# Linear attention rounds in another order on four engines

## The edit

All operations and their shapes stay. Each engine's list for a step gets another order, EVENTS and SLOTS follow it, and waits that named the last event of a list name the event that is last now. On VectorE the convolutions, which were emitted in groups of blocks and taps, are single operations with an event each, and from_state is split from the scaling of the query part. On ScalarE and GpSimd the operations get names, and their order is the list shown at the end of each part. outputs(x) waits only for the two copies that it reads instead of for the last of the four.

```diff
         EVENTS = {
-            "pe_front": "L0 L1 pk0 pk1 pq0 pq1 pv0 pv1 pv2 tkk0 tkk1 kk0 tkq0 tkq1 kk1",
-            "pe_back": "y0 tv0 tv1 z0 y1 tv2 tv3 z1 y2 z2 y3 z3 Y Z d0 s0 o0 e1 d1 g0 s1 o1 g1 e2 d2 g2 s2 o2 e3 g3 d3 o3",
-            "pe_out": "oT0 oT1 oT2 oT3 ou0 ou1",
-            "act_front": "D0 D1 xk0 xk1 xq0 xq1 xv0 xv1 xv2 siluk siluq kd0 kd1 sqq0 sqq1 siluv",
-            "act_back": "irkl irk Y2 TTf dl0 S0 X0 dl1 gs0 dl2 gs1 gs2 dl3 gs3",
-            "act_out": "sx msl rs oe0 oe1 oe2 oe3",
-            "dve_front": "yk0 yk1 yq0 yq1 cc yv0 yv1 yv2 A0 PT0 A1 PT1 eq V",
-            "dve_back": "m0 R0 t0 R1 m1 t1 R2 R3 m2 t2 m3 t3 Ra1 Q1 Sa1 X1 Ra2 Q2 X2 Sa2 Ra3 Q3 X3",
-            "dve_out": "ms og res0 res1",
-            "pool_front": "pad Dm DX kdc T1", "pool_decay": "gM",
+            "pe_front": "pk0 pk1 L1 L0 pq0 pv0 pv1 pq1 tkk0 tkk1 pv2 tkq1 tkq0 kk1 kk0",
+            "pe_back": "y0 z0 tv3 tv0 y1 z1 y2 tv1 tv2 z2 y3 z3 Y Z g0 d0 s0 g1 e1 d1 o0 s1 g3 e2 d2 o1 s2 o2 g2 "
+                "e3 d3 o3",
+            "pe_out": "oT0 oT3 oT1 oT2 ou1 ou0",
+            "act_out": "sx msl rs oe0 oe3 oe1 oe2",
+            "act_front": "xk0 xk1 D1 D0 xq0 xv0 siluk xv1 xq1 kd0 kd1 siluq xv2 sqq1 sqq0 siluv",
+            "act_back": "irkl irk Y2 TTf gs0 dl0 S0 gs1 dl1 gs3 X0 dl2 gs2 dl3",
+            "pool_out": "og1",
+            "pool_front": "pad Dm kdc DX T1",
             "pool_back": "TTd Sd1 Sd2 gtw",
-            "pool_out": "og1"}
+            "pool_ahead": "gM",
+            "dve_back": "m0 t0 m1 R3 R0 t1 m2 R1 t2 m3 t3 R2 Ra1 Q1 Sa1 Ra2 Q2 X1 Sa2 Ra3 Q3 X2 X3",
+            "dve_out": "ms og res1 res0",
+            "dve_front": "ck00 ck01 ck10 ck02 ck11 ck12 cv00 cq00 cv01 cq01 cq02 cq10 cq11 cv10 cq12 cv11 cc cv20 "
+                "A1 PT1 cv21 PT0 A0 cv12 cv02 cv22 V eq"}
         G, nth = {}, {}
         for group, members in EVENTS.items():
...
-        SLOTS = ("L0 0 D0, L1 0 D1, tv0 1 R0, tv1 1 R1, pk0 0 xk0, tv2 1 R2, tv3 1 R3, pk1 0 xk1, pq0 0 xq0, pq1 0 xq1, "
-                 "pv0 0 xv0, pv1 0 xv1, pv2 0 xv2, tkk0 0 kd0, tkk1 0 kd1, oT0 2 oe0, oT1 2 oe1, oT2 2 oe2, oT3 2 oe3, "
-                 "g0 1 gs0, g1 1 gs1, kk0 0 PT0, kk0 0 PT0, g2 1 gs2, tkq0 0 sqq0, g3 1 gs3, tkq1 0 sqq1, "
-                 "kk1 0 PT1, kk1 0 PT1, ou0 2 res0, ou1 2 res1")
+        SLOTS = ("pk0 0 xk0, pk1 0 xk1, L1 0 D1, tv3 1 R3, tv0 1 R0, L0 0 D0, pq0 0 xq0, tv1 1 R1, tv2 1 R2, "
+                 "pv0 0 xv0, oT0 2 oe0, pv1 0 xv1, pq1 0 xq1, g0 1 gs0, tkk0 0 kd0, tkk1 0 kd1, oT3 2 oe3, g1 1 gs1, "
+                 "pv2 0 xv2, tkq1 0 sqq1, g3 1 gs3, oT1 2 oe1, tkq0 0 sqq0, kk1 0 PT1, kk1 0 PT1, oT2 2 oe2, "
+                 "kk0 0 A0, kk0 0 A0, g2 1 gs2, ou1 2 res1, ou0 2 res0")
...

                 if front:
+                    project("pk0", 0)
+                if back:
+                    level_y(0)
+                if front:
+                    project("pk1", 1)
+                if back:
+                    level_z(0)
+                if front:
+                    exponents(1)
+                if back:
+                    tok_v(3)
+                    tok_v(0)
+                    level_y(1)
+                if front:
                     exponents(0)
-                    exponents(1)
-                if back:
-                    level_y(0)
-                    tok_v(0)
+                if back:
+                    level_z(1)
+                if front:
+                    project("pq0", 2)
+                if back:
+                    level_y(2)
                     tok_v(1)
-                    level_z(0)
-                if front:
-                    project("pk0", 0)
-                if back:
-                    level_y(1)
                     tok_v(2)
-                    tok_v(3)
-                    level_z(1)
-                if front:
-                    project("pk1", 1)
-                if back:
-                    level_y(2)
-                if front:
-                    project("pq0", 2)
-                if back:
                     level_z(2)
                 if front:
+                    project("pv0", 4)
+                if back:
+                    level_y(3)
+                if outp:
+                    outputs_T(0)
+                if back:
+                    level_z(3)
+                if front:
+                    project("pv1", 5)
+                if back:
+                    last_y()
+                if front:
                     project("pq1", 3)
                 if back:
-                    level_y(3)
-                if front:
-                    project("pv0", 4)
-                if back:
-                    level_z(3)
-                if front:
-                    project("pv1", 5)
-                if back:
-                    last_y()
-                if front:
-                    project("pv2", 6)
-                if back:
                     last_z()
+                    gates(0)
                 if front:
                     tok_kq("tkk0", 0, 0)
                 if back:
@@ -1306,49 +1313,49 @@
                 if front:
                     tok_kq("tkk1", 1, 0)
                 if outp:
-                    outputs_T(0)
+                    outputs_T(3)
                 if back:
                     outer(0)
+                    gates(1)
+                    from_state(1)
+                if front:
+                    project("pv2", 6)
+                if back:
+                    deltas(1)
+                if front:
+                    tok_kq("tkq1", 1, 1)
+                if back:
+                    inner(0)
+                    outer(1)
+                    gates(3)
                 if outp:
                     outputs_T(1)
                 if back:
-                    inner(0)
-                    from_state(1)
+                    from_state(2)
+                if front:
+                    tok_kq("tkq0", 0, 1)
+                    products(1)
+                if back:
+                    deltas(2)
                 if outp:
                     outputs_T(2)
-                    outputs_T(3)
-                if back:
-                    deltas(1)
-                    gates(0)
-                    outer(1)
+                if back:
                     inner(1)
-                    gates(1)
-                    from_state(2)
+                    outer(2)
                 if front:
                     products(0)
                 if back:
-                    deltas(2)
+                    inner(2)
                     gates(2)
-                    outer(2)
-                    inner(2)
-                if front:
-                    tok_kq("tkq0", 0, 1)
-                if back:
                     from_state(3)
-                    gates(3)
-                if front:
-                    tok_kq("tkq1", 1, 1)
+                if outp:
+                    outputs(1)
                 if back:
                     deltas(3)
-                if front:
-                    products(1)
                 if outp:
                     outputs(0)
                 if back:
                     inner(3)
-                if outp:
-                    outputs(1)
-
...
+                load_exp_ln(act)
+                if outp:
+                    out_squares()
+                if front:
+                    after(act, "cc", i - 1)
+                    spread("xk0", xk, yk, 0, 0)
+                    spread("xk1", xk, yk, 1, 0)
+                if outp:
+                    out_roots()
+                if front:
+                    decays(1)
+                if back:
+                    inverse_norms()
+                if front:
+                    decays(0)
+                    after(act, "eq", i - 1)
+                    spread("xq0", xq, yq, 0, 2)
+                    after(act, "pad", i)
+                    spread("xv0", xv, yv, 0, 4)
+                if outp:
+                    evict_oT(0)
+                if front:
+                    after(act, "ck12", i)
+                    after(act, "e3", i - 2)
+                    silu("siluk", lambda m: kq[i % 2][:, m, :, 0, :, :], yk, 2)
+                    spread("xv1", xv, yv, 1, 4)
+                if back:
+                    lower_right()
+                if front:
+                    spread("xq1", xq, yq, 1, 2)
+                if back:
+                    lower_left()
+                    after(act, "og1", j - 1)
+                    gate(0)
+                    after(act, "o2", j - 1)
+                    evict("d0", "dl0", dl[:, 0, :, :])
+                if front:
+                    keys(0)
+                if back:
+                    first_state()
+                if front:
+                    keys(1)
+                if back:
+                    gate(1)
+                if front:
+                    after(act, "cq12", i)
+                    after(act, "e3", i - 2)
                     silu("siluq", lambda m: kq[i % 2][:, m, :, 1, :, :], yq, 2)
```

(261 more changed lines are left out.)

188 lines of the change are left out of this document (58 added, 130 removed).

## What the kernel has to compute

```python
def _L1_attn_ref(x, ...):
    B, T, D = (2, 128, 256)
    H, DK, DV = (32, 48, 96)
    ...
    def short_conv(x, w):
        K = w.shape[1]
        xp = jnp.pad(x, ((0, 0), (K - 1, 0), (0, 0)))
        out = sum((xp[:, k:k + x.shape[1], :] * w[:, k] for k in range(K)))
        return jax.nn.silu(out)
    ...
        def step(S, inp):
            qt, kt, vt, gt, bt = inp
            S = S * jnp.exp(gt)[..., None, None]
            mem = jnp.einsum('bhk,bhkv->bhv', kt, S)
            delta = (vt - mem) * bt[..., None]
            S = S + jnp.einsum('bhk,bhv->bhkv', kt, delta)
            o = jnp.einsum('bhk,bhkv->bhv', qt * scale, S)
            return (S, o)
    ...
    h = rmsnorm(x, rms1_w)
    q = short_conv(h @ Wq, conv_q_w).reshape(b, t, H, DK)
    k = short_conv(h @ Wk, conv_k_w).reshape(b, t, H, DK)
    v = short_conv(h @ Wv, conv_v_w).reshape(b, t, H, DV)
    q, k = (l2norm(q), l2norm(k))
    g = -jnp.exp(A_log) * jax.nn.softplus(h @ Wa + dt_bias)
    beta = jax.nn.sigmoid(h @ Wb)
    o = gated_delta_rule(q, k, v, g, beta)
    gate = (h @ Wg).reshape(b, t, H, DV)
    o = rmsnorm(o, gnorm_w) * jax.nn.silu(gate)
    o = o.reshape(b, t, VD) @ Wo
```

## Where the time went without the edit

| | before |
|---|---|
| median of 3 runs | 2274.62 us (2269.88 to 2276.99) |
| profiled execution | 2255.34 us, span 2253.6 us |
| TensorE matmul busy | 1696.2 us (75% of the span) |
| VectorE busy | 1155.6 us (51%) |
| ScalarE busy | 751.2 us (33%) |
| GpSimd busy | 493.9 us (22%) |
| mean granted TensorE clock | 0.84 |
| decay exponents (first product of a round), first and last | 475.5 and 1700.0 us |

### One profiled run, no edit

One profiled execution on the slowest core, in us unless ns is written; L12 is line 12 of the kernel. 1 busy time (PEld: TensorE's weight loads), 2 busy tenths in 40 slices (PEclk: granted clock), 3 DMA queues, 4 the chain that ended last, 5 costly groups with the idle time before them and its releaser, 6 DMA issues. The chain is left out here.

```text
span 2253.6 us, 65926 instructions
## 1 busy us (share of the span) xinstructions
PE 1696.2 (75%) x29484; PEld 1111.0 (49%) x29484; DVE 1155.6 (51%) x2245; ACT 751.2 (33%) x1397; POOL 493.9 (22%) x420
## 2 busy tenths in 40 slices
PE   7999218857777778878778777778878768888864
PEld 4665114534445545555555555545545554455542
DVE  3653675444554554554554564554554532244377
ACT  3344102253233233233233333233333222133354
POOL 3100000022313313313313313313313321100033
PEclk9999558977788888888988888888888878899897
DMA  2000001110000000000000000000000003000000
GB/s 74 1 2 1 0 0 32 55 45 19 2 9 19 9 3 26 9 9 19 9 9 19 9 9 19 9 2 26 10 2 10 10 2 90 1 1 1 1 0 19
DMA packets 24669, 33.60 MB, mean 15 GB/s; under 512 B 4259, under 2 KB 20563, under 8 KB 24403
## 3 DMA queue, kind: packets, MB, share of 16 engines
q1 hardware_dynamic: 24403, 29.54, 4.3%
HBM read 27.44 MB, written 1.05 MB: 13 GB/s over the span
## 5 line engine op out<-in xcount | busy, mean ns | idle before, releaser
L1672 DVE SCALAR_TENSOR_TENSOR arena<-arena,g_cw 128x512 f32<-128x512 f32 x336 | 287.5, 910 | 12.9 <-ACT arena L1405 12.9
L1099 PE MATMUL ps<-x_T,g_kqv 128*128 128x512 f32 x448 | 264.4, 722 | 11.5 <-issue 7.1
L1404 ACT ACTIVATE arena<-ps 128x512 f32<-128x512 f32 x112 | 66.9, 598 | 411.6 <-PE ps L1099 411.6
L1240 PE MATMUL ps<-g_wg,x_T 128*128 128x384 f32 x256 | 119.8, 598 | 60.5 <-DVE arena L1755 60.5
L1120 PEld LDWEIGHTS ps<-arena 32*32 32x32 f32 x8192 | 85.4, 113 | 111.5 <-DVE arena L1870 46.4
L1416 ACT ACTIVATE arena<-ps 128x384 f32<-128x384 f32 x80 | 39.5, 494 | 300.9 <-PE ps L1171 299.9
L1131 PE MATMUL ps<-arena 32*32 32x16 f32 x8192 | 101.8, 188 | 41.7 <-issue 40.6
L1099 PEld LDWEIGHTS ps<-x_T,g_kqv 128*128 128x128 f32 x448 | 88.6, 218 | 85.6 <-issue 80.1
L1131 PEld LDWEIGHTS ps<-arena 32*32 32x32 f32 x8192 | 90.7, 117 | 79.1 <-issue 77.4
L1120 PE MATMUL ps<-arena 32*32 32x16 f32 x8192 | 93.9, 186 | 46.2 <-DVE arena L1870 33.1
L1729 DVE TENSOR_TENSOR arena<-ps,arena 128x384 f32<-128x384 f32 x48 | 26.6, 554 | 173.9 <-PE ps L1209 173.7
(11 more groups left out here) (338 smaller groups left out, 3571.8 us busy)
## 6 DMA issues: line engine op xcount, KB each, us to landing
g_kqv<-in_g_kqv SPq DMA_DIRECT2D x8, 896.0 KB, 4.5
g_wg<-in_g_wg SPq DMA_DIRECT2D x8, 384.0 KB, 3.0
g_wo<-in_g_wo SPq DMA_DIRECT2D x8, 384.0 KB, 3.0
m_wi<-in_m_wi SPq DMA_DIRECT2D x16, 128.0 KB, 2.2
arena<-in_f_w SPq DMA_DIRECT2D x2, 704.0 KB, 5.0
arena<-in_m_wgT SPq DMA_DIRECT2D x8, 176.0 KB
arena<-in_m_wuT SPq DMA_DIRECT2D x8, 176.0 KB
arena<-in_m_wdT SPq DMA_DIRECT2D x8, 176.0 KB
```

Source lines behind the costliest of these rows:

```text
L1099: ins = pe.matmul(p[:, :], g3_kqv[:, c, blk * P:(blk + 1) * P], h_T[:, c, i % 2 * 512:(i % 2 + 1) * 512] .rearrange("p (c b t) -> p b c t" ...
L1240: ins = pe.matmul(p[:, 0:GV], h_T[:, n, (NC * (j % 2) + c) * P:(NC * (j % 2) + c + 1) * P], g3_wg[:, n, :], start=(n == 0), stop=(n == DC ...
L1404: act.activation(x[:, m, :, PAD:], p, ACT.Copy)
L1672: ins = dve.scalar_tensor_tensor(y[:, m, :, :], x[:, m, :, tap:tap + S], g3_cw[:, hg, w + m, tap:tap + 1], y[:, m, :, :], ALU.mult, ALU.add)
```

## Forecast, written ahead of the run

TensorE was taken to set the pace of the 16 linear attention rounds, busy 66.52 of 82 us. From 2274.6 us, 120 us of waits and 52 us of clock were subtracted, about 2103 us; predicted 2105 us, range 2030 to 2210.

## Measured

Run time went down by 10.9%.

The kernel took 2026.91 us (median of 4 runs, 2022.49 to 2030.79) where the kernel before took 2273.3 us in 4 runs: a ratio of 0.8915 (95% interval 0.8889 to 0.8942). That is 246.4 us less. The forecast was 2105 us with a range from 2030: the direction was right, the gain about 77 us too small (246.4 where 169.6 us were forecast), and the time lies just under the range.

What follows compares the result with a forecast made beforehand.

Steps and rivals of the forecast that it cites:

- both waits go, 9 us a round: TensorE's waits in linear attention, last_z for the Y copy (4.95 us) and gates for a PSUM bank (4.0 us), should nearly go.
- about 1 us a round of new waits comes: VectorE gets convolutions and the normalising pass in front of masks and subtractions, charged with 1 us a round.
- nothing else of the idle time goes: Only the two waits less the charge counted: 8 us in each of 15 full rounds, 120 us; other idle time remains.
- as reserve: The 1.4 us wait for the transposed blocks (11.5 us in 8 rounds) may go too, but was not counted.
- the clock follows the two gaps: Behind the gaps TensorE's clock is low, 0.52 and 0.63; counted as 3.5 us a round, 15 times, 52 us.
- half of 7.2 us: Full clock behind both gaps would save 7.2 us a round; half counted, 3.5 us, because other idle time remains.
- 8 + 3.5 us: Forecast gain per full round: 8 us of waits (120 us over 15 rounds) plus 3.5 us of clock (52 us).
- the silu of q or the normalising pass might hold the recurrence: Strongest way to slower: they delay the copy of delta 1 and mask 2; at 1 us net a round, 2290 us; slower 0.09.

## Review

### Why the gain was forecast, and why it was too small

**The main cause.** The new order takes two waits out of every round of TensorE: the one of 4.9 us for ScalarE's copy of the last Y product, and the one of 4.0 us for a PSUM bank that VectorE emptied late. Each was followed by a stretch mostly at the lower clock level: in one round 0.52 over 9 us and 0.63 over 8 us. In the kernel before, the copy alone moved ahead of the third v copy and of the silu of k gave 90 us. The A and PT products of half 0 alone moved ahead on VectorE gave 68 us. Both together gave 164 us of the 246 us, with TensorE's own list unchanged.

**That both waits go, 9 us a round: right.** In 15 full rounds they held TensorE for 74.2 and 60.5 us, 9.0 us a round. Neither is among its waits after the change.

**That about 1 us a round of new waits comes: near in size, wrong in place.** The forecast charged it to VectorE's convolutions and normalising pass standing ahead of masks and subtractions. What grew instead are stops without a releaser, nearly all of them inside the streams of small level products, from 51.3 to 74.2 us, 1.5 us a round. The waits for VectorE and ScalarE shrank, but for a few single ones, the longest 2.3 us.

**That nothing else of the idle time goes: the step that failed.** The sum held the 1.4 us wait for the transposed pair blocks back "as reserve" and left out the waits of two output transposes for banks that ScalarE's key copies emptied, for the new state and for the subtraction of the state part. Read off, these four fell from 87.5 us (29.9 + 16.6 + 15.2 + 25.8) to 26.3 us (6.3 + 20.0) in 15 rounds, 4.1 us a round; the 6.3 us lie just ahead of the first of these rounds, so within them it was a little more. Idle time in all fell by 12.4 us a round (185.5 us in 15) where the sum had 8. A wait of 1.5 to 2 us is worth about its length: with the pair blocks also made earlier on GpSimd, on top of the two moves, that wait fell by 24.4 us and the kernel took some 33 us less (the spans of the two traces differ by 28.9 us). That the three others are worth theirs was not run.

**That the clock follows the two gaps: right, and its net share was nearly the forecast one.** The forecast took half of 7.2 us, 3.5 us a round. With both waits left as they are and TensorE kept busy in them by products that nobody reads, the kernel's own products took 3.6 us a round less at a clock of 0.92 instead of 0.85, and the kernel was 54 us faster. With both waits removed, busy time fell by 63.5 us in 15 rounds (4.2 us a round), also at 0.92. The whole change kept only 2.7 us (41.2 us in 15 rounds, at 0.88). The clock was lower in the level rounds than before: 0.74 over their 33 us in one round (0.65 over the last 24), where one round of the kernel before had 0.84 over 33 us. The projections, which stand mostly there, took 24.7 us more in the whole kernel (264.4 to 289.1), while the gates took 18.7 us less (119.8 to 101.1) and the deltas 14.9 us less (71.9 to 57.0). So a part of what the clock gave was given back there. The 2.7 us hold for the two profiled executions; that of the kernel before was 18 us under its median, and if the 13.6 us that the traces leave out were clock, the share would be 3.6 us a round.

By the Trainium skill, page "TensorE: Matmul & The Clock Gate", section "Part 1: The HAM clock gate", "the default state is throttled, and activity releases the throttle". The kernel with TensorE kept busy in the two waits agrees: 0.92 instead of 0.85, from activity alone. The level rounds after the change do not fit as simply: 0.65 over 24 us in which TensorE was busy for 21.30 us.

**Together.** 8 + 3.5 us were forecast for a full round and 12.4 + 2.7 measured, 15.1 us; over 15 rounds 226.7 us where the forecast had 172. The first step added 7.7 us, which the forecast did not count, the end of the kernel took 1.6 us back, and 13.6 us lie between the traces and the medians. Of the 7.7 us, 2.9 us are read off at the start of the step, which opens with the projection of k at 472.6 us and no longer with the decay exponents at 475.5 us, behind a wait of 3.1 us for GpSimd.

**That the silu of q or the normalising pass might hold the recurrence: it did not happen.** The deltas wait 20.0 us in 15 rounds for VectorE's subtraction, less than the 25.8 us before.

**What stays open.** Beyond the two waits and the pair blocks, some 45 us remain (the kernel with these three moves took 2070.37 us against 2026.91 us, or a ratio to the kernel before of 0.9124 against 0.8915). They are read from the waits of the two traces and not shown by a run. No run tells apart the new places of the projections from those of ScalarE's and VectorE's small operations. Nor is it settled what takes the clock down in the level rounds. On top of the two moves, five products in the wait ahead of them did not hold it up and did not change the time (a ratio of 0.9264 against 0.9272). The stops inside the streams and the small products themselves remain as candidates; in the round looked at the clock fell behind stops of 1.65 and 1.76 us. What the stops wait for is open too. The page of the profile lists 3.75 MB of instructions among the DMA transfers, the same before and after; whether TensorE stops for its instructions no run shows.

### What to carry to other kernels

Where one engine sets the pace of a software pipeline, list all its waits in one period, down to half a microsecond, and price each at its full length: here the small ones made 4.1 us a round, nearly half of what the two large ones did. That price holds only where nothing else waits behind: with the two large waits alone removed, idle time fell by 6.1 of their 9.0 us a round, because other waits grew. For each wait look at the releasing engine's queue just ahead of the releasing operation; moving one or two operations there gave 90 and 68 us with no change of the waiting engine's list. An idle gap of 4 to 5 us of TensorE costs more than its length, because the products behind it run at the lower clock; but where a wait cannot be removed, filling it is worth only the second part.

### What the runs showed of the hardware

- TensorE's low clock could be bought off with useless work: 28 products of 128x128 a round, 100.2 us in 15 rounds, in the two waits, raised the granted clock of the rounds from 0.85 to 0.92 and made the kernel 54 us faster.
- A clock of 0.65 came also where TensorE was busy for 21.30 of 24 us, where streams of 32x32 weights against 32x16 data, with stops of 0.72 to 1.76 us in them, alternate with projections. A wait of 1.36 us ahead of the deltas, in the same round, left the clock at 1.00.
- Streams of 128 small products (1.26 us at full clock) stopped in their middle for up to 2.1 us before and 2.0 us after, with no releaser in the profile. These stops grew from 44.2 to 71.9 us in 15 rounds when other waits went away; they are now the largest part of TensorE's 99.0 us of idle time.
- The 336 convolution steps of VectorE took 964 ns each after the change and 910 ns before, the same instructions on the same shapes, with less idle time around them. The medians are 748 and 743 ns and the longest 2490 and 2492 ns, so the mean moved by more of the long ones. VectorE's busy time rose by 25 us, and it cost nothing that the waits show.
